# Edge stage of a fused graph-network kernel: running sums kept in PSUM, products and picks moved between engines

## The chip, the cores and the metric

The kernel runs on one core of one Trainium2 chip. The metric is device time in microseconds of one execution, the median of several runs. The core has TensorE (PE), VectorE (DVE), ScalarE (ACT), GpSimd (POOL) and SyncE (SP), which run their own instruction streams and meet only at semaphores.

## What is computed

Four layers in a row on 1250 nodes of 512 features: a segment mean, a mixture of experts with two of eight experts for each row, a message-passing layer over 40000 edges, and a second mixture of experts. The change touches the edges of the third layer only. Cut to that:

```python
h = edge_feats
for W in (W_mlp1, W_mlp2, W_mlp3):
    h = SILU_2MOM * silu(h @ W / sqrt(W.shape[0]))
w1, w2, w3, w4 = split(h @ W_mlp4 / sqrt(64), 4, axis=-1)     # 128 each
s0, s1 = x0[sender], x1[sender]                                # gathered rows
y0, y1 = edge_attrs[:, 0:1], edge_attrs[:, 1:4]
p1 = w1 * s0 * y0
p2 = (w2 * s0)[:, :, None] * y1[:, None, :]
p3 = w3[:, :, None] * s1 * y0[:, None, :]
p4 = w4 * einsum('eum,em->eu', s1, y1) / sqrt(3)
msg0 = segment_sum(concat([p1, p4]), receiver)
msg1 = segment_sum(concat([p2, p3]), receiver)
```

## The kernel before

The edges lie sorted by receiver, padded to `NTILE` = 352 tiles of 128 edges; a tile's receivers lie in one window of `WN` = 32 nodes. Four tiles (`Q`) make a step, so there are `STEPS` = 88 steps. A step's four tiles come from four separate quarters of the edges, and each owns one quarter of the 128 partitions of the sum (32 nodes). The edge stage runs from about 853 to 1500 us of the span.

In each step these things happen.

- GpSimd gathers the senders' rows, one indirect DMA for each tile (line 1950), into a ring of `NGAT` = 8 tiles. For the fourth tile of each step it also makes the two products of the `s0` part (`products_of`, line 1939), from a copy of the weights in SBUF, because it can't read PSUM.
- TensorE makes the edge weights (`weights_of`, line 1735: four fp32 products 64x128 by 64x512, two for each pair of tiles) into the four banks `tp_bank`. There is one such bank for each tile, so a pair of banks can be written again only when VectorE has made its messages.
- The small MLP on the edge features runs one batch of eight tiles ahead. Its products (`mlp_product`, lines 1689, 1695, 1702) and ScalarE's functions (`mlp_function`, lines 1324, 1328, 1332, 1336) are put into two gaps of each step by a fixed list, `mlp_gaps`: layer 2 and layer 3 in the first and second gap of an even step, layer 0 (every other time) and layer 1 in the gaps of an odd one. TensorE waits before each such product for the function before it.
- ScalarE makes the picks of the next step (`picks_of`, line 1392): one-hot of the receiver (a bf16 tile `hot`, made by VectorE for four steps at once, line 1015) times one of the four edge attributes, 16 activations 128x32 each. It also copies the fourth tile's weights out of PSUM (`copy_weights`, line 1400).
- VectorE makes the messages, one pair of tiles at a time (`messages_of`): line 1030 for the `s0` products (two tiles for the first pair, one for the second), line 1034 for the `s1` products (1536 values a partition).
- TensorE sums a step up (`sum_up`): with the picks as the stationary operand, four products of 512 columns for the plain attribute (c = 0, line 1749) into the first half of `sum_pair` and twelve of 256 columns for the other three (line 1752) into the second half. Each half is one PSUM bank. The sum of a step starts afresh (`start=True`).
- VectorE closes the step (`close`, line 1048): run_sum[s] = run_sum[s-1] * g_same[s] + sum_pair, in one operation on 1024 values a partition. `g_same` is 1 where the window goes on and 0 where a new one begins. `sum_up` of the next step waits for that.
- SyncE stores each run_sum, one of a ring of three, to DRAM (line 2140), from where the finished windows are gathered after the stage.

TensorE's order in iteration s is: weights of s, MLP gap one, `sum_up(s-1)`, MLP gap two. VectorE's is: hot (every fourth step), messages of s (first pair, second pair), `close(s-1)`. ScalarE's is: copy of the weights of s, MLP gap one, half of the picks of s+1, MLP gap two, the other half. The messages of step s wait for the weights (`p_tp`), the gathered rows and `sum_up(s-2)`, whose message buffer they take.

## Time and profile before

| | us |
|---|---|
| median of 3 runs (1632.21 to 1638.76) | 1635.27 |
| the profiled execution | 1640.19 |
| its span | 1638.4 |

Engine busy time over the whole span, by the page: PE 87%, DVE 73%, ACT 62%, POOL 61%. TensorE's clock was at its full level for 0.93 of the span on the mean. All times of single rows come from this one profiled execution. In a row of a timeline the first number is the start, the second the time from the start of its first instruction to the end of its last; "xN" counts them, and an fp32 product stands as two records. An arrow in brackets tells what ended the idle time before the row; "remote" there means an event that the profile can tie to no instruction. TensorE's starts are recorded, its ends are modelled.

### The profile page before, as it was taken

The page shows a single profiled execution, that of the slowest core. Times are in us where ns is not written, and L with a number is a line of the kernel's source. Part 1 is how long each engine was busy: PE and PEld are TensorE (multiplying, and loading weights), DVE is VectorE, ACT ScalarE, POOL GpSimd, SP SyncE. Part 2 cuts the span into 40 slices and gives each one's busy share as a digit, 9 for nine tenths or more (in the row PEclk, how much of TensorE's full clock was granted, in tenths as well). Part 3 has the DMA queues.
Part 4 walks back from the last instruction along what each step waited for, and adds up shares of the span by engine and source line. Part 5 has one row for each costly group of instructions (what it writes and reads, how often), then busy time and mean ns, then how long its engine had stood idle before and what let it go on. Part 6 is the DMA issues. An engine that isn't in the chain of part 4 may idle for free. (4 is left out here: it accounts for less than half of the span.)

```text
span 1638.4 us, 26142 instructions
## 1 busy us (share of the span) xinstructions
PE 1429.6 (87%) x8774; PEld 852.9 (52%) x8774; DVE 1201.2 (73%) x1457; ACT 1022.3 (62%) x2442; POOL 996.0 (61%) x850
## 2 busy tenths in 40 slices
PE   5938999999999999999488878878888887888999
PEld 3626658874888488848253323333333332334787
DVE  7887649972999299929556777877778777785665
ACT  6347548863888288828166666766667666673433
POOL 4155768888888888878425656665666666663000
PEclk9759999999999999999798989888889889989999
DMA  9255592786547677351546767666667667764421
GB/s 322 113 224 168 157 351 30 249 313 198 173 151 284 185 254 255 98 180 18 145 166 193 218 220 214 216 212 208 213 219 224 217 209 230 214 218 162 153 97 59
DMA packets 91614, 316.66 MB, mean 193 GB/s; under 512 B 23754, under 2 KB 25988, under 8 KB 80859
## 3 DMA queue, kind: packets, MB, share of 16 engines
q1 hardware_dynamic: 45832, 202.57, 33.2%
q0 software_dynamic: 45648, 112.41, 26.6%
q8 instruction: 71, 1.16, 0.3%
q14 instruction: 63, 0.52, 0.1%
HBM read 378.96 MB, written 77.16 MB: 278 GB/s over the span
## 5 line engine op out<-in xcount | busy, mean ns | idle before, releaser
L1903 POOL DMA_INDIRECT sorted_edges<-arena x320 | 483.8, 1512 | 111.9 <-issue 97.6
L1950 POOL DMA_INDIRECT arena<-node_table,arena x352 | 337.7, 959 | 273.3 <-DVE arena L1034 164.9
L905 DVE TENSOR_TENSOR weights_hl<-arena,weights_hl 128x1024 fp32r<-128x1024 f32 x342 | 405.1, 1222 | 62.9 <-ACT weights_hl L1234 55.7
L1234 ACT ACTIVATE weights_hl<-arena 128x1024 fp32r<-128x1024 f32 x342 | 351.8, 1059 | 46.9 <-PE pair L1596 45.9
L1392 ACT ACTIVATE arena<-arena 128x32 f32<-128x32 bf16 x1408 | 359.1, 343 | 2.1 <-DVE arena L1015 2.1
L1596 PE MATMUL pair<-weights_hl,rows_hl 128*128 128x512 f32 x1368 | 326.2, 396 | 4.6 <-ACT weights_hl L1234 3.0
L1034 DVE TENSOR_TENSOR arena<-pair,arena 128x1536 f32<-128x1536 f32 x176 | 307.6, 1748 | 0.0
L1596 PEld LDWEIGHTS pair<-weights_hl,rows_hl 128*128 128x128 f32 x1368 | 251.9, 189 | 70.2 <-DVE weights_hl L905 10.1
L1735 PE MATMUL pair<-arena 64*128 64x512 f32 x704 | 193.1, 622 | 17.4 <-issue 9.1
L1048 DVE SCALAR_TENSOR_TENSOR arena<-arena,pair 128x1024 f32<-128x1024 f32 x88 | 112.4, 1278 | 128.8 <-remote 97.9
L1596 PE MATMUL pair<-weights_hl,hidden_hl 128*128 128x512 f32 x684 | 165.7, 395 | 0.0
L1752 PE MATMUL pair<-arena 128*32 128x256 f32 x2112 | 159.4, 443 | 0.0
L1752 PEld LDWEIGHTS pair<-arena 128*32 128x32 f32 x2112 | 82.1, 128 | 110.7 <-issue 90.0
L1596 PEld LDWEIGHTS pair<-weights_hl,hidden_hl 128*128 128x128 f32 x684 | 125.0, 188 | 25.5
L1749 PE MATMUL pair<-arena 128*32 128x512 f32 x704 | 115.2, 731 | 24.4 <-DVE arena L1048 22.9
L1030 DVE TENSOR_TENSOR arena<-pair,arena 128x512 f32<-128x512 f32 (+1 forms) x176 | 96.9, 551 | 31.0 <-DMA arena<-node_table,arena 9.6
L924 DVE TENSOR_TENSOR arena<-pair,arena 128x512 f32<-128x512 f32 x69 | 47.3, 685 | 95.8 <-PE pair L1633 59.7
L1735 PEld LDWEIGHTS pair<-arena 64*128 64x128 f32 x704 | 64.2, 189 | 96.1 <-issue 93.7
L1702 PE MATMUL pair<-arena 64*64 64x256 f32 x704 | 64.1, 435 | 49.1 <-ACT arena L1328 43.9
L1272 ACT ACTIVATE arena<-pair 128x512 f32<-128x512 f32 x69 | 41.4, 599 | 95.6 <-PE pair L1633 81.9
L1328 ACT ACTIVATE arena<-pair 128x512 f32<-128x512 f32 x44 | 26.3, 597 | 102.3 <-remote 68.8
L1336 ACT ACTIVATE arena<-pair 128x512 f32<-128x512 f32 x44 | 26.2, 596 | 97.3 <-remote 69.1
(287 smaller groups left out, 1622.4 us busy)
## 6 DMA issues: line engine op xcount, KB each, us to landing
arena<-in_w SPq DMA_DIRECT2D x73, 2048.0 KB
arena<-in_w SPq DMA_DIRECT2D x85, 1024.0 KB
sums<-arena SPq DMA_DIRECT2D x88, 512.0 KB
other_down<-in_w SPq DMA_DIRECT2D x8, 1024.0 KB
arena<-in_v SPq DMA_DIRECT2D x16, 512.0 KB, 4.2
pair_rows<-arena SPq DMA_DIRECT2D x1, 5934.0 KB
arena<-pair_rows SPq DMA_DIRECT2D x23, 256.0 KB
arena<-node_table,arena POOLq DMA_INDIRECT x352
```

The costliest lines, as they stand in the source:

```text
L905: v.tensor_tensor(out=part[s][:, 1], in0=by_chunk(n)[4], in1=part[s][:, 0].bitcast(F32), op=ALU.subtract).then_inc(v_low, 1)
L1030: v.tensor_tensor(out=m[:, 0:n, 0:2], in0=weights[:, 0:n, :, 1], in1=rows_in[:, 0:n, 0:1].to_broadcast([128, n, 2, MUL]), op=ALU.mult)
L1034: v.tensor_tensor(out=m[:, :, 2:8].rearrange("p t b u -> p t (b u)"), in0=weights[:, :, :, 0].rearrange("p t w u -> p (t w) u").unsqueeze( ...
L1048: v.scalar_tensor_tensor(out=run_sum[s % NSUM], in0=run_sum[(s - 1) % NSUM], scalar=g_same[:, s:s + 1], in1=sum_pair[:, :], op0=ALU.mult, ...
L1234: a.activation(out=part[s][:, 0], in_=cols, func=ACT.Copy).then_inc(a_high, 1)
L1392: done = a.activation(out=picks[s % NPICK][:, j, c], in_=hot[s // HOT_STEPS % NHOT][:, :, s % HOT_STEPS, j], func=ACT.Copy, scale=recs[:, ...
L1596: mm = pe.matmul(out=bank[:, :], lhsT=st[:, a], rhs=part[s][:, w, half * 512:(half + 1) * 512], start=begins and (a, w) == (0, 0), stop=en ...
L1735: pe.matmul(out=tp_bank[(i + h) % Q], lhsT=act3[batch % 2][p, k * 128:(k + 1) * 128], rhs=m4_sb[p], start=True, stop=True).then_inc(p_tp, 1)
L1749: mm = pe.matmul(out=bank, lhsT=pick, rhs=m[:, 1:5], start=True, stop=True, skip_group_check=True)
L1752: mm = pe.matmul(out=bank.rearrange("p (b u) -> p b u", b=4)[:, c - 1:4:4 - c], lhsT=pick, rhs=m[:, 0:c + 5:c + 4], start=c == 1, stop=Tru ...
L1903: g.indirect_dma_start(out=sorted_edges, out_offset=bass.IndirectOffsetOnAxis(ap=slot_i[:, j:j + 1], axis=0), in_=er[:, j, :], in_offset=N ...
L1950: g.indirect_dma_start(out=row, out_offset=None, in_=table, in_offset=bass.IndirectOffsetOnAxis(ap=senders[:, i:i + 1], axis=0)).then_inc( ...
```

## The change

The running sums stay in PSUM. `sum_up` begins afresh only in step 0 and adds onto what is there in all others. After the products of c = 0 it counts a new semaphore, `p_plain`, so that the first bank can be taken while the second is still being summed. `close` moves from VectorE to ScalarE and becomes four activations of 128x512: for each half, a copy into `run_sum` (counted in `a_out`) and, but for the last step, a rescaling in place by `g_same` of the next step (counted in `a_kept`). `sum_up(s)` waits for `a_kept` of each half before it writes there; it no longer waits for VectorE's close.

VectorE makes the picks of three of the four tiles in one operation (`VPICK` = 3, 128x384 values), and both pairs' `s0` products in full, so GpSimd's products and the copy of the weights go away. ScalarE makes the picks of the fourth tile only, in four activations. ScalarE's order becomes: MLP gap one, picks of s, `close(s-1)`, MLP gap two. VectorE's becomes: hot, picks of s, messages of s. The picks are made in their own step and no longer one ahead on ScalarE.

```diff
-NGAT, NSUM, NPICK, NHOT, HOT_STEPS = 8, 3, 3, 2, 4
+NGAT, NSUM, NPICK, NHOT, HOT_STEPS, VPICK = 8, 3, 3, 2, 4, 3
...
 # VectorE
@@ messages_of @@
-                n = 2 - h
                 weights = tp[:, :].rearrange("p (t w v u) -> p t w v u", t=2, w=2, v=2)
-                v.tensor_tensor(out=m[:, 0:n, 0:2], in0=weights[:, 0:n, :, 1],
-                                in1=rows_in[:, 0:n, 0:1].to_broadcast([128, n, 2, MUL]), op=ALU.mult)
-                if h:
-                    v.wait_ge(a_wcopy, s + 1)
+                v.tensor_tensor(out=m[:, :, 0:2], in0=weights[:, :, :, 1],
+                                in1=rows_in[:, :, 0:1].to_broadcast([128, 2, 2, MUL]), op=ALU.mult)
...
-            def close(s):
-                v.wait_ge(p_sum, s + 1)
-                v.wait_ge(v_sum, s + 1)
-                if s >= NSUM:
-                    v.wait_ge(d_sum[s % NSUM], 16 * (s // NSUM))
-                if s == NSUM - 1:
-                    v.wait_ge(d_zero, 32)
-                v.scalar_tensor_tensor(out=run_sum[s % NSUM], in0=run_sum[(s - 1) % NSUM], scalar=g_same[:, s:s + 1],
-                                       in1=sum_pair[:, :], op0=ALU.mult, op1=ALU.add).then_inc(v_sum, 1)
+            def picks_of(s):
+                v.wait_ge(v_hot, s // HOT_STEPS + 1)
+                if s >= NPICK:
+                    v.wait_ge(p_sum, s - NPICK + 1)
+                v.tensor_tensor(out=picks[s % NPICK][:, 0:VPICK],
+                                in0=hot[s // HOT_STEPS % NHOT][:, :, s % HOT_STEPS, 0:VPICK].rearrange(
+                                    "p n j -> p j n").unsqueeze(2).to_broadcast([128, VPICK, 4, WN]),
+                                in1=by_step[:, s, 0:VPICK, 2:6].unsqueeze(3).to_broadcast([128, VPICK, 4, WN]),
+                                op=ALU.mult).then_inc(v_pick, 1)
...
-            for s in range(STEPS + 1):
+            for s in range(STEPS):
                 if s % HOT_STEPS == 0 and s + HOT_STEPS < STEPS:
                     hot_of(s // HOT_STEPS + 1)
-                if s < STEPS:
-                    messages_of(s, 0)
-                    messages_of(s, 1)
-                if s:
-                    close(s - 1)
+                picks_of(s)
+                messages_of(s, 0)
+                messages_of(s, 1)
...
 # ScalarE
-                for j in (2 * h, 2 * h + 1):
+                for j in range(VPICK, Q):
                     for c in range(4):
...
-            def copy_weights(s):
...
+            def close(s):
+                if s >= NSUM:
+                    a.wait_ge(d_sum[s % NSUM], 16 * (s // NSUM))
+                if s == NSUM - 1:
+                    a.wait_ge(d_zero, 32)
+                for h, ready in enumerate((p_plain, p_sum)):
+                    half = slice(512 * h, 512 * (h + 1))
+                    a.wait_ge(ready, s + 1)
+                    a.activation(out=run_sum[s % NSUM][:, half], in_=sum_pair[:, half], func=ACT.Copy).then_inc(a_out, 1)
+                    if s + 1 < STEPS:
+                        a.activation(out=sum_pair[:, half], in_=sum_pair[:, half], func=ACT.Copy,
+                                     scale=g_same[:, s + 1:s + 2]).then_inc(a_kept, 1)
+            for s in range(STEPS + 1):
+                if s < STEPS:
+                    for r, layer in mlp_gaps[s][0]:
+                        mlp_function(r, layer)
+                    picks_of(s)
+                if s:
+                    close(s - 1)
+                if s < STEPS:
+                    for r, layer in mlp_gaps[s][1]:
+                        mlp_function(r, layer)
...
 # TensorE, sum_up
-                pe.wait_ge(g_msg, s + 1)
-                pe.wait_ge(a_pick, 2 * (s + 1))
-                pe.wait_ge(v_sum, s + 1)
+                pe.wait_ge(v_pick, s + 1)
+                pe.wait_ge(a_pick, s + 1)
                 for c in range(4):
+                    if s and c < 2:
+                        pe.wait_ge(a_kept, 2 * s - 1 + c)
...
-                            mm = pe.matmul(out=bank, lhsT=pick, rhs=m[:, 1:5], start=True, stop=True,
+                            mm = pe.matmul(out=bank, lhsT=pick, rhs=m[:, 1:5], start=s == 0, stop=True,
...
-                                           rhs=m[:, 0:c + 5:c + 4], start=c == 1, stop=True, skip_group_check=True)
+                                           rhs=m[:, 0:c + 5:c + 4], start=s == 0 and c == 1, stop=True,
+                                           skip_group_check=True)
+                    if c == 0:
+                        mm.then_inc(p_plain, 1)
...
 # GpSimd
-            def products_of(s):
...
-            for i in range(NGAT):
+            for i in range(NTILE):
                 gather(i)
...
 # SyncE
             for i in range(STEPS - 1):
-                s.wait_ge(v_sum, i + 2)
+                s.wait_ge(a_out, 2 * (i + 1))
                 s.dma_start(out=sums[i * NP:(i + 1) * NP], in_=run_sum[i % NSUM]).then_inc(d_sum[i % NSUM], 16)
```

After the stage, TensorE's first transposes of the sums wait for `a_out` in place of VectorE's last close.

## Rows read from the trace of the kernel before

**Rows 1.** page part 2: granted TensorE clock in 40 slices of the span
```profile
PEclk9759999999999999999798989888889889989999
```

**Rows 2.** stretches: busy time of each engine, PEclk, DMA share, GB/s
```profile
853.00:1500.00 647.00, 529.35 (x4547) 204.71 (x4547) 496.80 (x460) 431.31 (x1611) 396.49 (x435) 0.89 0.68 213
...
1000.30:1007.10 6.80, 5.39 (x40) 1.69 (x40) 5.31 (x6) 5.21 (x19) 2.68 (x4) 0.52 0.57 186
1024.20:1027.60 3.40, 2.46 (x16) 0.90 (x20) 3.40 (x5) 3.40 (x15) 0.07 (x1) 0.54 0.49 204
```

**Rows 3.** groups by line and shape, 870 to 1500 us
```profile
L1392 ACT ACTIVATE arena<-arena 128x32 f32<-128x32 bf16 x1363 | 347.8, 343 | 0.0
...
L1034 DVE TENSOR_TENSOR arena<-pair,arena 128x1536 f32<-128x1536 f32 x172 | 300.6, 1748 | 0.0
...
L1048 DVE SCALAR_TENSOR_TENSOR arena<-arena,pair 128x1024 f32<-128x1024 f32 x87 | 111.2, 1278 | 122.4 <-remote 91.4 <-PE pair L1752 30.9
...
L1400 ACT ACTIVATE edge_weights<-pair 128x256 f32<-128x256 f32 x86 | 31.4, 366 | 2.5 <-PE pair L1735 2.5
...
L1336 ACT ACTIVATE arena<-pair 128x512 f32<-128x512 f32 x42 | 25.0, 596 | 96.4 <-remote 69.1 <-PE pair L1702 27.3
...
L1015 DVE TENSOR_TENSOR arena<-arena 128x512 bf16<-128x512 bf16 x20 | 8.4, 422 | 0.0
```

**Rows 4.** timeline of a clean step: start, us, engine, line, count, idle before
```profile
984.87 1.89 PE L1735 MATMUL pair<-arena 64*128 64x512 f32 x8
985.39 1.28 DVE L1048 SCALAR_TENSOR_TENSOR arena<-arena,pair 128x1024 f32<-128x1024 f32 x1 [1.12 <-PE pair L1752]
...
986.58 0.68 DVE L1030 TENSOR_TENSOR arena<-pair,arena 128x512 f32<-128x512 f32 x1
986.69 0.66 PE L1702 MATMUL pair<-arena 64*64 64x256 f32 x8
...
987.18 1.75 DVE L1034 TENSOR_TENSOR arena<-pair,arena 128x1536 f32<-128x1536 f32 x1
987.28 1.06 PE L1749 MATMUL pair<-arena 128*32 128x512 f32 x8
...
988.85 0.41 DVE L1030 TENSOR_TENSOR arena<-pair,arena 128x256 f32<-128x256 f32 x1
989.18 1.75 DVE L1034 TENSOR_TENSOR arena<-pair,arena 128x1536 f32<-128x1536 f32 x1
...
990.16 2.04 PE L1735 MATMUL pair<-arena 64*128 64x512 f32 x8
...
990.85 1.27 DVE L1048 SCALAR_TENSOR_TENSOR arena<-arena,pair 128x1024 f32<-128x1024 f32 x1
```

**Rows 5.** timeline of the next stretch, in which all three engines stop
```profile
993.12 1.50 PE L1752 MATMUL pair<-arena 128*32 128x256 f32 x24
...
994.04 2.05 ACT L1392 ACTIVATE arena<-arena 128x32 f32<-128x32 bf16 x8
...
994.89 1.75 DVE L1034 TENSOR_TENSOR arena<-pair,arena 128x1536 f32<-128x1536 f32 x1
...
999.59 1.28 DVE L1048 SCALAR_TENSOR_TENSOR arena<-arena,pair 128x1024 f32<-128x1024 f32 x1 [2.96 <-remote]
...
1001.06 0.60 ACT L1328 ACTIVATE arena<-pair 128x512 f32<-128x512 f32 x1 [4.97 <-remote]
...
1001.71 1.13 PE L1702 MATMUL pair<-arena 64*64 64x256 f32 x8 [3.80 <-ACT arena L1328]
```

**Rows 6.** waits, 870 to 1500 us: us in total, times, longest
```profile
DVE arena L1048 <- remote: 91.4, 31, 4.5
...
PE pair L1702 <- ACT arena L1328: 43.4, 13, 4.1
...
PE pair L1689 <- ACT arena L1336: 25.4, 7, 3.8
PE pair L1749 <- DVE arena L1048: 22.9, 10, 3.3
```

More of the change, by code:

```diff
@@ L392, in program @@
         g_packed, v_sumrow = sem("records_packed"), sem("sum_rows_known")
-        v_sum, v_hot, v_msg = (sem(n) for n in ("summed_up", "hot_made", "messages_made"))
-        a_pick, a_mlp = sem("picks_made"), sem("mlp_activated")
-        a_wcopy, g_msg = sem("edge_weights_copied"), sem("fourth_tile_products")
+        v_blank, v_hot, v_msg = (sem(n) for n in ("zero_rows_made", "hot_made", "messages_made"))
+        a_pick, v_pick, a_mlp = sem("last_tile_picks"), sem("first_tiles_picks"), sem("mlp_activated")
+        a_out, a_kept = sem("sums_copied_out"), sem("sums_kept")
         p_prod, p_tp, p_sum = sem("mlp_product"), sem("edge_weights"), sem("step_summed")
+        p_plain = sem("step_first_half")
         a_p4, p_sums_T, a_sums_T, p_extra, v_extra, v_ehot, p_o, v_o = (sem(n) for n in (
@@ L1013, in hot_of @@
                 if g >= NHOT:
-                    v.wait_ge(a_pick, 2 * (g - NHOT + 1) * HOT_STEPS)
+                    v.wait_ge(a_pick, (g - NHOT + 1) * HOT_STEPS)
+                    v.wait_ge(v_pick, (g - NHOT + 1) * HOT_STEPS)
                 v.tensor_tensor(out=hot[g % NHOT].rearrange("p n s j -> p n (s j)"), in0=node_of,
@@ L1394, in picks_of @@
                 done.then_inc(a_pick, 1)
-            def copy_weights(s):
-                a.wait_ge(p_tp, (s + 1) * Q)
-                if s >= 2:
-                    a.wait_ge(g_msg, s - 1)
-                a.activation(out=w_copy[s % 2].rearrange("p (w u) -> p w u", w=2), in_=tp_bank[Q - 1].rearrange("p (w v u) -> p w v u", w=2, v=2)[:, :, 1], func=ACT.Copy).then_inc(a_wcopy, 1)
-            for h in range(2):
-                picks_of(0, h)
-            for s, gap in enumerate(mlp_gaps):
-                copy_weights(s)
-                for h in range(2):
-                    for r, layer in gap[h]:
-                        mlp_function(r, layer)
-                    if s + 1 < STEPS:
-                        picks_of(s + 1, h)
+            def close(s):
[13 more added lines that the diff above has]
+                    for r, layer in mlp_gaps[s][0]:
+                        mlp_function(r, layer)
+                    picks_of(s)
[4 more added lines that the diff above has]
+                        mlp_function(r, layer)
             def split_in(e):
@@ L1429, in scalar @@
             a.wait_ge(p_sum, STEPS)
-            a.wait_ge(v_sum, STEPS + 1)
+            a.wait_ge(a_out, 2 * STEPS)
             for u in range(NT + 1):
@@ L1778, in tensor @@
             pe.wait_ge(v_msg, NTILE)
-            pe.wait_ge(v_sum, STEPS + 1)
+            pe.wait_ge(a_out, 2 * STEPS)
             def turn_sums(u):
@@ L1929, in gpsimd @@
                           ).then_inc(g_packed, 1)
-            def products_of(s):
-                i = s * Q + Q - 1
-                g.wait_ge(a_wcopy, s + 1)
-                g.wait_ge(d_gat[i % NGAT], 16 * (i // NGAT + 1))
-                if s >= 2:
-                    g.wait_ge(p_sum, s - 1)
-                g.tensor_tensor(out=msg_pair[s % 2 * 2 + 1][:, 1, 0:2],
-                                in0=w_copy[s % 2].rearrange("p (w u) -> p w u", w=2),
-                                in1=gat_pair[i % NGAT // 2][:, 1, 0:1].to_broadcast([128, 2, MUL]), op=ALU.mult
-                                ).then_inc(g_msg, 1)
             def gather(i):
@@ L1958, in gpsimd @@
             g.wait_ge(g_packed, 6)
-            for i in range(NGAT):
+            for i in range(NTILE):
                 gather(i)
-            for s in range(STEPS + 1):
-                for i in range(s * Q + NGAT, s * Q + NGAT + Q):
-                    if i < NTILE:
-                        gather(i)
-                    if i % Q == 1 and s < STEPS:
-                        products_of(s)
             g.wait_ge(v_sumrow, 1)
```

13 lines of the change are left out of this document (4 added, 9 removed).

## The prediction

> **What bounds the kernel now.** I read the clock first. It is full through the experts' stage and falls to 0.8 or 0.9 in each slice from the middle of the span on, which is the edge stage [rows 1]. The stretch from 853 to 1500 us holds that stage: 647 us for 88 steps, 7.35 us a step, with VectorE busy 497, TensorE 529, ScalarE 431 and GpSimd 396, at a mean clock of 0.89 [rows 2]. No engine is full on the mean, so the stage has phases, and the timeline has to tell them apart.
>
> In a clean step VectorE has no idle time: close, `s0` products, `s1` products, and again for the second pair, from one close at 985.39 to the next at 990.85, 5.46 us [rows 4]. Every fourth step adds the hot tile of 0.42 [rows 3]; taking off the 0.09 by which neighbouring operations overlap here, that is 0.08 a step, so 5.54. TensorE is nearly as full: from the weights at 984.87 to the next at 990.16 it needs 5.29, with an MLP product in the first gap whose start lies 0.59 before the sum's [rows 4]. That gap is so filled in half of the steps; in the others it holds a shorter product or none, so TensorE needs between 4.70 and 5.29 there. With 4.85 for those, my estimate is 5.07 on the mean. VectorE bounds a clean step, TensorE is half a microsecond behind.
>
> Then all stops. TensorE's last product of a sum ends at 994.62 by its row, VectorE is free at 996.64 and ScalarE at 996.09, yet close starts at 999.59, ScalarE's MLP function at 1001.06, and TensorE's next product, which waits for that function, at 1001.71 [rows 5]. By the code close waits for the sum, its own predecessor and a store three steps old, and the function only for TensorE's products. What both have in common is a completion of TensorE, so I read "remote" as TensorE's counts coming late, though its recorded starts went on. I call this a hold. It comes 31 times, about every third step, 91.4 us of VectorE's waits, 2.95 each [rows 6]. Behind a hold the clock is at its lower level, 1.2 GHz: 0.52 over 6.8 us behind this one, 0.54 over 3.4 us behind the next [rows 2]. There TensorE's work takes twice as long and it alone bounds. So three steps of some 22 us are: two bound by VectorE, one hold, one step bound by TensorE at half rate. Why TensorE holds, no row says, and nothing in the change is aimed at it.
>
> **VectorE's part.** Close goes: its start to that of the next operation is 1.19. The second `s0` product becomes like the first: from 0.33 between starts to 0.60, plus 0.27 [rows 4]. The picks, 128x384, are new. Nearest are the `s0` products of 256 and 512 values, 0.41 and 0.68 [rows 4]; halfway is 0.55, and 0.46 with the overlap off. The bounds are these two rows less 0.09, 0.32 and 0.59. It reads SBUF where they read PSUM, and strided bf16, which could move it either way, so I stay in the middle. VectorE then needs 5.46 - 1.19 + 0.27 + 0.46 = 5.00, with the hot tile 5.08. It sheds 0.46 of 5.54.
>
> **TensorE's part.** It does the same products. Adding in PSUM in place of overwriting should cost nothing, since the stream of columns is the same; no row shows it apart. At 5.07 plus a hand-over it becomes the bound or shares it, because the banks of the weights are single: a pair is written only when VectorE is done with it, and VectorE goes on only when it is written. I add 0.13 for those and take 5.20 a clean step, 0.34 less than 5.54. The bounds are VectorE's full 0.46 and 0.10 (if each step costs TensorE 5.29 and 0.15 of hand-over). This pays where VectorE bounds now, two steps in three or 58: 20 us, bounds 6 and 27. In the half-rate third I count nothing.
>
> **One more count of TensorE.** `p_plain` is counted once a step. No row here shows what a count costs by itself, so the sum takes nothing for it. The Trainium skill ("TensorE: Matmul & The Clock Gate", section "The cost: per-tile semaphore tail") says that increments on completion go one after the other, at 26.3 ns each. By that page 88 of them are an estimated 2.3 us, and the forecast would be 1616 in place of 1614. No run here shows it.
>
> **ScalarE's part.** A step now holds 16 picks at 2.05/8 (4.1), the copy of weights 0.37 and the MLP functions, 0.95 on the mean by their 0.60: 5.4 [rows 3, 5]. After: 4 picks (1.0), the functions (0.95) and four 128x512 activations. The two copies are like the MLP function's form, 0.60 each [rows 3]. The rescaling reads and writes PSUM, which no row has; between 0.37, the copy of 256 columns, and twice 0.60, I take 0.60 by the row of equal size and source. That makes 2.4 and 4.4 in all, 0.8 less than TensorE's 5.2: hidden. Its order is the matter. Behind `p_sum` come a copy and a rescaling (1.2), then the function of gap two, and TensorE wants that function before its next gap one, after its own gap two (0.59) and the weights (1.8) [rows 4]. 1.2 + 0.6 with 0.1 for each semaphore is 2.0 against 2.4: covered by 0.4 in a clean step. If that cover is gone (a rescaling over 1.0), TensorE waits for the rest. The rescaled banks are wanted later still. The picks now have to be ready in their own step, yet both engines make them a whole step of TensorE's before `sum_up(s)`.
>
> **Behind a hold** the order decides more. Ten times TensorE's sum waits for VectorE's close, 2.3 each [rows 6]. There the rescaling takes close's place: between 1.6 gained, if the plain half had been counted before the hold (close's 1.28 and its hand-over go), and 0.4. I take 1.0, ten times: 10 us gained. Twenty times TensorE waits for a function of ScalarE (13 and 7) [rows 6], before which ScalarE now does one half (1.2) or both (2.4). In the row shown the function could start only 1.47 after close [rows 5], which covers the one half and not the other; at some holds there is less cover. I take 0.5 lost, twenty times: 10 us. Net 0, bounds 16 gained (1.6 ten times, nothing lost) and 18 lost (0.4 ten times against 1.1 twenty times).
>
> **GpSimd and the queues.** Its products go (one a step), and with them the gathers' wait behind them, so the gathers are issued a little sooner. GpSimd was busy 396 of 647 us [rows 2], so nothing is gained. SyncE's stores are issued a copy later; a buffer is taken again three steps, some 15 us, on. I count 0 for both. What would go wrong is a store not landed, which now would block ScalarE instead of VectorE.
>
> **The end.** TensorE's transposes waited for a close of 1.28; one copy of 0.60 takes its place: 0.7 less.
>
> **The sum.** Against the profiled execution: 1640.2 - 20 - 0 - 1 = 1619. It stands 4.9 over the median shown, so in the median 1635.3 - 21 = 1614.
>
> **The rivals.**
> ScalarE's queue behind the holds decides, and the kernel is slower. The plain half's count is held too, both halves lie before the function, and the restart costs 18 us as bounded above. The later restart also leaves the clock down longer: stretches at half rate are 3.4 or 6.8 us [rows 2], and if ten of the short ones become long, each loses half of 3.4, 17 us. With the 21 gained that is 1649. It decides from 0.7 us lost at a hold on (21 over 30). For it speaks that TensorE does wait for the function at twenty holds; against it the 1.47 of cover and the ten holds that gain. The Trainium skill (same page, section "What's actually happening") says that activity releases the throttle and idleness brings it back; the low stretches behind both holds agree.
>
> TensorE is the bound already: only 6 of the 20 us come, with 1 for the end 1628, no change. For it speaks that TensorE is full in rows 4; against it that it then waits for VectorE now and then.
>
> Holds get rarer. If they come by what all engines issue, the stage's 11600 instructions (132 a step) [rows 2] fall by ten a step (nine of ScalarE's, one of GpSimd's), 8% fewer holds, 2.4. Each costs 2.95 and some 2.6 of clock: 13 us, so 1601. If TensorE's waits for VectorE's close caused them, they vanish: 91 us and the half of 142 us at half rate (0.11 of clock over 647 us, doubled), 1452.
>
> The change doesn't relieve: the in-place rescaling costs twice 0.60, ScalarE needs 5.6 and the mentioned cover goes. Clean steps get 0.1 longer and nothing is gained: 1644.
>
> **How the numbers follow.** Forecast 0.42 (1605 to 1624), rarer holds 0.14, none 0.02, TensorE bound already 0.19, ScalarE behind the holds 0.18, slow rescaling 0.05. 0.5% is 8 us, about what can be told from no change here. Faster 0.42 + 0.14 + 0.02 = 0.58, same 0.19, slower 0.18 + 0.05 = 0.23. Faster and slower cases hold most of it, so the range goes from 1592 to 1650; the forecast's own is 1605 to 1624.
>
> **What would show it.** Clean steps of 5.2 on TensorE with no idle time, and on VectorE small waits for the weights: right. VectorE full at 5.5: the picks cost about 0.9. Holds about every third step, each followed by low clock: right; another count of them is the third rival. ScalarE's function of gap two starting over 1.5 us after TensorE's late count, and more low clock: the first rival. A rescaling row over 1.0: the last.

## The result, and the profile after

The changed kernel is slower: 1663.09 us (1660.61 to 1667.43), against 1634.57 us for the kernel before on the same chip, a ratio of 1.0176 (1.016 to 1.0191). The forecast was 1614 with a range to 1650. The runs below were made on other chips, where the kernel before takes 1611 to 1614 us and once 1634; the change, run again on one of them, takes 1.0205 (1.017 to 1.024) of its time. So every ratio below is to the kernel before in the same set of runs.

The stretch of the edge stage comes first, over 680 us; its line answers to the first of [rows 2]. TensorE's granted clock, which [rows 1] showed by slices, is 0.90 in it. This is a mean of two levels, 1.0 and 0.5: about a fifth of the stretch ran at the lower one. (The 0.93 given for the kernel before is such a mean too, and not the share of time at the full level.)

```profile
850.00:1530.00 680.00, 536.87 (x4571) 202.76 (x4572) 473.96 (x458) 357.71 (x848) 340.76 (x346) 0.90 0.65 203
```

TensorE's sums now run from 852.7 to 1523.0 us, where they ran from 859.6 to 1499.0. That is 30.9 us more for the same 88 steps, of which 6.9 come back by an earlier start and 1.6 at the end: 22.4, the difference of the spans (1660.8 and 1638.4). VectorE, ScalarE and GpSimd are all busy for less time in the longer stage. What grew is waiting.

The groups of 870 to 1520 us, by line and shape, answer to [rows 3]: count, then busy time and mean ns, then the idle time before with what ended it. L1044 is VectorE's picks, L1402 ScalarE's copy out, L1404 its rescaling in place.

```profile
L1944 POOL DMA_INDIRECT arena<-node_table,arena x333 | 328.6, 987 | 314.3 <-DVE arena L1032 228.9 <-issue 85.4
L1032 DVE TENSOR_TENSOR arena<-pair,arena 128x1536 f32<-128x1536 f32 x170 | 297.0, 1747 | 0.0
L1030 DVE TENSOR_TENSOR arena<-pair,arena 128x512 f32<-128x512 f32 x170 | 116.4, 684 | 190.6 <-PE pair L1740 104.5 <-remote 86.1
L1404 ACT ACTIVATE pair<-pair,arena 128x512 f32<-128x512 f32 x171 | 112.7, 659 | 0.0
L1402 ACT ACTIVATE arena<-pair 128x512 f32<-128x512 f32 x171 | 101.5, 594 | 206.1 <-remote 138.8 <-PE pair L1758 46.0 <-PE pair L1755 20.8
...
L1044 DVE TENSOR_TENSOR arena<-arena 128x384 f32<-128x384 bf16 x84 | 70.6, 840 | 0.0
```

The picks took 0.84 each, not 0.55; the rescaling 0.66, not 0.60. The last column tells more. VectorE had 122.4 us of idle time, nearly all before close [rows 3]. Now it has 190.6, all before an `s0` product, and over half of that is waiting for TensorE's weights, not for a late count. The waits of the same stretch, answering to [rows 6] (us in total, times, longest):

```profile
ACT arena L1402 <- remote: 138.8, 44, 6.0
DVE arena L1030 <- PE pair L1740: 104.5, 38, 3.9
DVE arena L1030 <- remote: 86.1, 25, 3.7
...
PE pair L1694 <- ACT arena L1333: 77.2, 20, 4.5
...
PE pair L1707 <- ACT arena L1325: 25.3, 19, 4.7
```

One hold in the timeline answers to [rows 5] (start, us, what, idle time before):

```profile
1009.07 0.60 ACT L1402 ACTIVATE arena<-pair 128x512 f32<-128x512 f32 x1 [4.71 <-remote]
1009.41 0.69 DVE L1030 TENSOR_TENSOR arena<-pair,arena 128x512 f32<-128x512 f32 x1 [3.68 <-remote]
1009.56 0.66 ACT L1404 ACTIVATE pair<-pair,arena 128x512 f32<-128x512 f32 x1
...
1010.13 0.60 ACT L1333 ACTIVATE arena<-pair 128x512 f32<-128x512 f32 x1
...
1010.78 0.48 PE L1694 MATMUL pair<-arena 128*128 128x128 f32 x1 [4.53 <-ACT arena L1333]
...
1011.19 1.94 PE L1755 MATMUL pair<-arena 128*32 128x512 f32 x8
...
1012.04 0.95 POOL L1944 DMA_INDIRECT arena<-node_table,arena  x1 [4.27 <-DVE arena L1032]
...
1012.90 2.79 PE L1758 MATMUL pair<-arena 128*32 128x256 f32 x24
...
1018.13 0.69 DVE L1030 TENSOR_TENSOR arena<-pair,arena 128x512 f32<-128x512 f32 x1 [3.34 <-PE pair L1740]
```

TensorE's late count releases ScalarE at 1009.07 and VectorE at 1009.41. ScalarE makes one half of close before the MLP function (1010.13), and TensorE starts 0.65 after that. From then it runs at half rate, at a granted clock of 0.50 from 1010 to 1015: the plain sum takes 1.94 (1.06 in a clean step of this kernel), the other sums 2.79 (1.48). VectorE finishes its two pairs and picks, and from 1014.8 has nothing to do for 3.3 us, since close isn't its work any more and the weights that it needs next are not made.

I sorted the steps of each profiled stream from the trace, by whether a count of TensorE's sum came over 2.5 us late in a step (hold), else whether its clock was low in it (half rate). This is my own reckoning, used again below: number of steps, mean length, VectorE's mean idle time, in us.

```
            clean             hold              half rate         87 steps
before      31 x 5.80 (0.24)  28 x 9.37 (3.69)  28 x 7.00 (1.31)  638.2
after       41 x 6.48 (1.02)  23 x 9.13 (3.73)  23 x 8.43 (3.04)  669.5
```

Holds became rarer, every fourth step in place of every third. A half-rate step became 1.4 us longer, and a second step with idle time appeared in each round. That second step runs at full clock, so it stands under "clean": these steps went from 5.80 us with 0.24 idle to 6.48 with 1.02.

### The profile page after: what moved, and what is told of

Same layout as the page of the kernel before. It is cut to its first block, busy times and chain, and to the rows that moved or that the text cites. A ratio compares the mean times of both kernels' runs of the same rounds, so it can differ in the third digit from the quotient of the medians.

```text
span 1660.8 us, 24925 instructions
## 1 busy us (share of the span) xinstructions
PE 1435.8 (86%) x8774; PEld 849.4 (51%) x8774; DVE 1186.1 (71%) x1457; ACT 940.8 (57%) x1648; POOL 928.3 (56%) x762
## 4 chain that ended last, share of the span: by engine, by line
PE 33%; POOL 25%; issue 12%; ACT 9%; DVE 9%; another core or an unknown queue 8%; DMA 4%; DVEq 0%; SPq 0%; ACTq 0%; POOLq 0%
POOL sorted_edges L1912 22%; PE pair L1758 5%; PE pair L1755 4%; PE pair L1601 4%; PE pair L1740 4%; ACT pair L1404 3%; PE pair L1851 3%; PE pair L1862 3%; DVE arena L1032 2%; DMA node_sums<-arena 2%; POOL node_sums L1922 2%; PE pair L1707 2%; ACT arena L1389 1%; PE pair L1638 1%
## 5 line engine op out<-in xcount | busy, mean ns | idle before, releaser
L1944 POOL DMA_INDIRECT arena<-node_table,arena x352 | 347.0, 986 | 361.5 <-DVE arena L1032 236.6
L1912 POOL DMA_INDIRECT sorted_edges<-arena x320 | 470.0, 1469 | 114.5 <-issue 100.2
L1030 DVE TENSOR_TENSOR arena<-pair,arena 128x512 f32<-128x512 f32 x176 | 120.4, 684 | 206.1 <-PE pair L1740 111.1
L1402 ACT ACTIVATE arena<-pair 128x512 f32<-128x512 f32 x176 | 104.5, 594 | 215.3 <-remote 144.4
L1758 PE MATMUL pair<-arena 128*32 128x256 f32 x2112 | 163.0, 429 | 4.4 <-issue 3.5
L1740 PEld LDWEIGHTS pair<-arena 64*128 64x128 f32 x704 | 60.7, 189 | 116.9 <-issue 90.5
L924 DVE TENSOR_TENSOR arena<-pair,arena 128x512 f32<-128x512 f32 x69 | 47.3, 685 | 98.3 <-PE pair L1638 47.0
L1404 ACT ACTIVATE pair<-pair,arena 128x512 f32<-128x512 f32 x174 | 114.6, 659 | 0.0
L1269 ACT ACTIVATE arena<-pair 128x512 f32<-128x512 f32 x69 | 41.3, 599 | 98.5 <-PE pair L1638 76.8
L1389 ACT ACTIVATE arena<-arena 128x32 f32<-128x32 bf16 x352 | 94.5, 344 | 0.0
L1638 PE MATMUL pair<-arena 128*64 128x512 f32 x352 | 87.1, 603 | 0.3 <-DMA arena<-in_w 0.3
```

Source lines behind the costliest of these rows:

```text
L1030: v.tensor_tensor(out=m[:, :, 0:2], in0=weights[:, :, :, 1], in1=rows_in[:, :, 0:1].to_broadcast([128, 2, 2, MUL]), op=ALU.mult)
L1389: done = a.activation(out=picks[s % NPICK][:, j, c], in_=hot[s // HOT_STEPS % NHOT][:, :, s % HOT_STEPS, j], func=ACT.Copy, scale=recs[:, ...
L1404: a.activation(out=sum_pair[:, half], in_=sum_pair[:, half], func=ACT.Copy, scale=g_same[:, s + 1:s + 2]).then_inc(a_kept, 1)
L1740: pe.matmul(out=tp_bank[(i + h) % Q], lhsT=act3[batch % 2][p, k * 128:(k + 1) * 128], rhs=m4_sb[p], start=True, stop=True).then_inc(p_tp, 1)
L1758: mm = pe.matmul(out=bank.rearrange("p (b u) -> p b u", b=4)[:, c - 1:4:4 - c], lhsT=pick, rhs=m[:, 0:c + 5:c + 4], start=s == 0 and c == ...
L1912: g.indirect_dma_start(out=sorted_edges, out_offset=bass.IndirectOffsetOnAxis(ap=slot_i[:, j:j + 1], axis=0), in_=er[:, j, :], in_offset=N ...
```

## The experiments

### Where holds come from

The kernel before, with one thing taken from its gathers each time. `b_nogather` issues none after the first eight.

```diff
             def gather(i):
...
+                    return
```

> The kernel before without the gathers of tiles 8 to 351 (their messages are made from the rows of the first eight, so this part of the computation is left out). If TensorE's late counts come from the traffic of the gathers or from GpSimd's work on them: no holds of 4 to 6 us are left, VectorE's 91 us of waits on them go and the clock stays up, so the edge stage takes about 88 x 5.6 = 493 us in place of 638 and the kernel about 1490. If they come from TensorE's own work or counts: 28 holds as before, 1635 within 10 us.

1479.09 us (one execution, like the other three runs of this section), 0.918 of the time before (1610.79). No count came late, the clock never fell in the steady part, and a step was 5.53 us with VectorE full: 450.0 of the 450 us from 870 to 1320.

`b_small` gathers the same number of rows, 64 bytes of each in place of 2048.

```diff
-                g.indirect_dma_start(out=row, out_offset=None, in_=table,
+                few = 512 if i < NGAT else 16
+                g.indirect_dma_start(out=row[:, 0:few], out_offset=None, in_=table.rearrange("n (a c) -> (n a) c", c=few),
```

> The kernel before with the gathers of tiles 8 to 351 fetching 16 values a row in place of 512 (the rest of a row keeps what the first eight tiles brought; that part of the computation is left out). GpSimd issues as many gathers with as many rows, but a 32nd of the bytes. If the holds come from GpSimd's issuing or from the number of rows: 25 to 35 holds as before and the time of the kernel before within 1%. If they come from the bytes moved into SBUF: no holds, as without any gathers, a step of 5.5 us and 0.92 of the time of the kernel before.

1603.02 us, 0.993 of 1613.73, with 36 holds. The bytes are not the cause.

`b_spload` moves the full bytes by plain loads of 128 rows, which SyncE issues.

```diff
 # SyncE
+                for t in range((i + 2) * Q, (i + 3) * Q):
+                    if t < NTILE:
+                        load_tile(t)
```

> The kernel before with each gather replaced by a plain load of 128 neighbouring rows of the same table, issued by SyncE on its own queue (the rows aren't the senders' rows then; that part of the computation is changed). The same bytes reach the same buffers under the same waits, but GpSimd issues nothing. If the holds come from the bytes: still some 28 holds of 4 to 6 us. If they come from GpSimd's indirect DMAs: none, a step of 5.5 to 5.6 us, 0.92 of the time of the kernel before.

1507.87 us, 0.934, no hold, a step of 5.78. The stretches 870 to 1320 us of the kernel before and of this one (busy of PE, PEld, DVE, ACT, POOL; clock, DMA share, GB/s):

```profile
870.00:1320.00 450.00, 368.97 (x3199) 142.34 (x3199) 345.60 (x321) 307.08 (x1147) 278.93 (x305) 0.89 0.69 215
```

```profile
870.00:1320.00 450.00, 416.44 (x4047) 162.29 (x4051) 431.80 (x409) 397.79 (x1457) 56.44 (x77) 1.00 0.80 272
```

More bytes per us, and a full clock. So holds come with GpSimd's indirect DMAs, not with traffic. Whether it takes their being indirect, or only their being issued by GpSimd, is not told apart: no run has GpSimd issue plain loads. `b_once` counted the weights once a pair, 176 counts of TensorE fewer.

```diff
-                              start=True, stop=True).then_inc(p_tp, 1)
+                               start=True, stop=True)
+                mm.then_inc(p_tp, 1) if h else None
```

> The kernel before, with TensorE counting the edge weights once for each pair of tiles in place of once for each tile: five counts a step in place of seven. If the holds come from TensorE's counts piling up: they get rarer by about 5/7, 20 in place of 28, each worth some 5.5 us, so about 1590. If not: 28 holds, 1635 within 5 us.

1614.06 us against 1610.79 (1607.12 to 1616.00), 34 holds in place of 28: nothing gained, and counts piling up are not the cause. The Trainium skill ("TensorE: Matmul & The Clock Gate", section "The cost: per-tile semaphore tail") would make it an estimated 4.6 us less; this run doesn't show them.

### ScalarE's queue

`a_fnfirst` puts the function of gap two between the two halves of close.

```diff
                 for h, ready in enumerate((p_plain, p_sum)):
                     half = slice(512 * h, 512 * (h + 1))
+                    if h:
+                        for r, layer in between:
+                            mlp_function(r, layer)
```

> The changed kernel, with one difference in ScalarE's order: in a step's close, the MLP function of gap two stands ahead of the second half's copy and rescaling, not behind it. Theory A (ScalarE's queue behind the holds makes the change slow): in the changed kernel the function starts 1.06 us later than TensorE's late count allows, at 20 holds or more, and the following step then runs at half rate from a later start; taking 1.2 us off at each of 23 holds gives 23 x 1.2 = 28 us at most, some 1638 us. Theory B (VectorE's picks at 0.84 and its single-buffered weights make it slow): the function was not in anyone's way, 1663 within 5 us. Theory C (TensorE's late counts alone set the pace): 1663, with as many holds.

1.0173 (1.012 to 1.0225). `a_norescale` leaves the rescaling out, so sums of closed windows are carried on.

```diff
-                        a.activation(out=sum_pair[:, half], in_=sum_pair[:, half], func=ACT.Copy,
-                                     scale=g_same[:, s + 1:s + 2]).then_inc(a_kept, 1)
```

> The changed kernel without the two rescalings of a step (sums of closed windows are then carried on, which part of the computation is left out); TensorE waits for the two copies in their place. Theory A (ScalarE's queue): 1.3 us less of ScalarE's work a step, half of it between TensorE's late count and the MLP function, so a hold is left 0.66 us or more earlier, 23 times, and clean steps lose any wait on it: 1.005 to 1.01 of the kernel before. Theory C (the holds and VectorE set the pace, ScalarE is never late): 1.018 of the kernel before, no change.

1.014 (1.0097 to 1.0182). `a_fnnores` does both.

> The changed kernel with both taken from ScalarE's queue: the MLP function of the second gap ahead of the close's second half, and no rescaling in place (windows that have closed are carried on in the sums, so this part of the result is left out). Each alone gave ratios of 1.017 and 1.014 against 1.018 to 1.020 of the change. Theory A (the queue is the whole loss): the two add up and the half-rate step is back at the 7.0 us of the kernel before, ratio 1.000 or below. Theory C (the rest comes from VectorE, which now has nothing to do while TensorE sums at half rate, since the closes that it did then are gone and the banks of the weights are single): half-rate steps stay at 7.5 us or more and the ratio at 1.010.

1.015 (1.0086 to 1.0213). They don't add up. In `a_fnfirst` and `a_fnnores` the second idle step goes (clean steps 5.64 and 5.67) and more holds come (29 in each), so most of the gain is taken back. ScalarE's queue is worth some 0.5% of the 2% lost, clear of noise only in `a_norescale`, whose four executions all lie under the six of the change on the same chip. The half-rate steps of these two stay at 7.5 to 7.9. `a_vpick2` moved one tile's picks from VectorE to ScalarE.

```diff
-NGAT, NSUM, NPICK, NHOT, HOT_STEPS, VPICK = 8, 3, 3, 2, 4, 3
+NGAT, NSUM, NPICK, NHOT, HOT_STEPS, VPICK = 8, 3, 3, 2, 4, 2
```

> The changed kernel with VectorE making the picks of two tiles (128x256 values) and ScalarE those of the other two (8 activations in place of 4). Theory B (the picks' 0.84 us on VectorE): the operation falls to about 0.58, 0.26 less a step on VectorE, which is without idle time in about half of the 88 steps: 11 to 23 us less, 1640 to 1652. Theory A (ScalarE's queue): one more us of ScalarE's work stands before each close, so the restart behind a hold doesn't get better, and clean steps may get worse: 1663 to 1680.

1.0351 (1.0309 to 1.0394). Taking work off VectorE brought nothing here, but the same edit puts four more activations before each close on ScalarE, so it doesn't clear the picks by itself. `a_light` below relieves VectorE without that. `after_again` is the change itself, run beside `a_norescale`.

> The changed kernel once more, beside the others of this group on one chip, because the kernel before took 1611 us on the chip of the last group and 1635 on the first. Both theories: the ratio to the kernel before stays at 1.018 within 0.005 whatever this chip's level is. If the ratio itself moves by more than 0.01, comparisons across groups say nothing about small edits.

1.0205 (1.017 to 1.024).

### The change without gathers

`a_spload` is the change with SyncE's plain loads, as in `b_spload` (the rows are not the senders').

> The changed kernel with the same loads as in the run in which SyncE's plain loads of 128 neighbouring rows took the place of the kernel before's gathers (its rows are not the senders'): no indirect DMA runs in the stream, so no hold should come, and what is left is the clean step of the change. That run of the kernel before had 0.934 of the time before, 5.78 us a step. Theory A (the clean part of the prediction stands and the whole loss is behind the holds): the changed kernel is then faster than the kernel before in the same surroundings, a step of 5.65 us, some 11 us less in all, ratio 0.927. Theory B (the change loses in clean running as well, VectorE's picks at 0.84 us having taken what its closes gave back, and ScalarE's queue costing in every step): a step of 5.9 to 6.1 us, ratio 0.940 to 0.950.

1466.6 us, 0.908 (0.9048 to 0.9113), where `b_spload` stood at 0.934. The stretch as above:

```profile
870.00:1320.00 450.00, 438.51 (x4348) 170.20 (x4340) 448.86 (x437) 334.28 (x812) 0.00 (x0) 1.00 0.85 292
```

A step is 5.40, VectorE is full and TensorE nearly (438.5 of 450). Of the 0.38 to `b_spload`'s 5.78, some 0.2 is that kernel's own wait for the loads:

```profile
DVE arena L1030 <- DMA arena<-node_table: 15.5, 24, 1.0
```

Against the 5.53 of `b_nogather`, where VectorE is full too, the change gains 0.13. So in clean running it does relieve, and the loss appears only where GpSimd's gathers run.

### GpSimd's part

`a_gpsimd` gives the plain products of each step's last tile back to GpSimd, with ScalarE's copy of the weights.

```diff
-                v.tensor_tensor(out=m[:, :, 0:2], in0=weights[:, :, :, 1],
+                n = 2 - h
+                v.tensor_tensor(out=m[:, 0:n, 0:2], in0=weights[:, 0:n, :, 1],
...
+            def products_of(s):
...
+                    if i % Q == 1 and s < STEPS:
+                        products_of(s)
```

> The changed kernel with one part undone: GpSimd makes the plain products of each step's last tile again, from ScalarE's copy of its weights. VectorE's step falls by some 0.3 us (5.63 to 5.3), ScalarE's grows by the copy, 0.37 us, ahead of its picks and close. Theory A (ScalarE's queue behind holds is what loses, VectorE mostly waits): the copy adds 0.37 us to some 46 held and half-rate steps, VectorE's relief counts in some 20 full steps: within 0.5% of the changed kernel, ratio to the kernel before 1.016 to 1.025. Theory B (VectorE's load loses the time): 0.3 us in 87 steps, 26 us less, ratio 1.004. A third reading (GpSimd's free run of gathers makes the holds' pattern): the pattern goes back to three steps a hold, 28 holds or more.

0.9793 (0.974 to 0.9845), 1578.61 us against 1614.24: 2% better than the kernel before and 4% better than the change at its 1.0205 on another chip. Neither theory A nor theory B had it; the third reading had named the gathers, and no time. `a_ffg` adds the order of `a_fnfirst`.

> The same with the MLP function of the second gap put ahead of the close's second half as well. With that order alone the changed kernel had 34 full steps of 5.64 us, 29 holds and 24 half-rate steps of 7.9 us, ratio 1.017. Theory A: the function is out of ScalarE's queue, so VectorE's relief now counts in the 34 full steps, 10 us less, less what the copy of the weights adds behind holds (0.37 in 24 half-rate steps, 9 us): ratio 1.017, no change. Theory B: 26 us less, ratio 1.001.

0.9729 (0.9663 to 0.9795). Four runs take the part apart. `a_light` has VectorE's relief alone: `n = 2 if s < 2 else 2 - h`, and nobody makes the products.

> The changed kernel with VectorE's plain products of each step's last tile left out and made by nobody (from the third step on that part of the messages is stale); GpSimd only gathers, ScalarE has no copy. VectorE's step falls by 0.27 us. Theory V (VectorE's load at this point decides, since it sets how much slack each late count meets): ratio 0.98. Theories P and S: only the full steps gain, 0.27 us in some 20 to 40 steps, 5 to 10 us: ratio 1.010 to 1.018.

1.0227 (1.0186 to 1.0268): the relief brings nothing. `a_copy` has ScalarE's copy and the wait for it alone.

> The changed kernel, whole, with ScalarE's copy of the last tile's weights put back (nobody reads the copy) and VectorE's second pair waiting for it, as in the run with GpSimd's products. It adds 0.37 us to ScalarE's queue. Theory S (the copy sets ScalarE's order: it now waits for the step's weights before picks and close, and late counts meet it there): ratio 0.985. Theories P and V: slower than the changed kernel by 0.37 us in some 45 held and half-rate steps, ratio 1.025 to 1.03.

1.0206 (1.0154 to 1.0257): nothing. `a_dummy` has GpSimd's instruction alone, on values that nobody uses.

```diff
+            def between_gathers(s):
+                i = s * Q + Q - 1
+                g.wait_ge(p_tp, (s + 1) * Q)
+                g.wait_ge(d_gat[i % NGAT], 16 * (i // NGAT + 1))
+                if s >= 2:
+                    g.wait_ge(p_sum, s - 1)
+                g.wait_ge(v_insub, s + 1)
+                g.tensor_tensor(out=w_copy[s % 2].rearrange("p (w u) -> p w u", w=2),
...
+                    if i % Q == 1 and s < STEPS:
+                        between_gathers(s)
```

> The changed kernel, whole, with one more instruction on GpSimd: where the kernel before had its products, between the second and the third gather of each step, it multiplies a 128x256 block that nobody uses, behind the same waits. Theory P (the spacing of the gathers decides how often and how long counts are late): most of the gain of the run with GpSimd's products comes back, ratio to the kernel before 0.98 to 0.99, and holds that stop VectorE fall from 25 to about 10. Theories V (VectorE's load) and S (ScalarE's copy and the wait for it): no change from the changed kernel, 1.018 to 1.025.

0.9719 (0.9682 to 0.9756), 1567.37 us. An instruction without use makes the changed kernel 4.8% faster than its 1.0205, and it moves no load off any engine. VectorE was stopped by late counts 7 times, near the 10 that theory P expected. The waits of `a_dummy`, 870 to 1520 us:

```profile
ACT arena L1404 <- remote: 98.2, 40, 3.4
...
DVE arena L1032 <- PE pair L1743: 41.2, 60, 2.4
DVE arena L1032 <- remote: 20.2, 7, 4.0
```

ScalarE still meets 40 late counts, but the longest is 3.4 in place of 6.0, and VectorE is stopped by them 7 times in place of 25. GpSimd is now busy for 410 of 550 us, where it was for 282. From 870 to 1420 us, the kernel with the instruction first, the change after it:

```profile
L1960 POOL DMA_INDIRECT arena<-node_table,arena x334 | 325.1, 973 | 132.8 <-issue 73.7 <-DVE arena L1034 59.0 <-DMA arena<-node_table,arena 0.2
L1951 POOL TENSOR_TENSOR edge_weights<-arena 128x256 f32<-128x256 bf16 x85 | 85.3, 1004 | 4.9 <-DMA arena<-node_table,arena 3.3
```

```profile
L1944 POOL DMA_INDIRECT arena<-node_table,arena x285 | 281.8, 989 | 269.7 <-DVE arena L1032 196.6 <-issue 73.1
```

In the change GpSimd issues four to eight gathers back to back, then stands for VectorE, which stands for the count: 3.5 us on the mean (196.6 in 56 times), 4.3 at the longest. With the instruction, one for every four gathers, it issues more gathers in the same time and stands far less. `a_waits` keeps only the instruction's three waits, `a_short` only an instruction, of 128x32 values and without these waits.

```diff
+                g.tensor_tensor(out=w_copy[s % 2][:, 0:32], in0=local_dst[:, 0:32], in1=local_dst[:, 0:32], op=ALU.mult
```

> The changed kernel, whole, with GpSimd waiting between the second and the third gather of each step for what the products waited for (the step's weights, the landing of its last tile's gather, the sum two steps back), and no instruction there. Theory W (a wait paces the gathers: GpSimd can't run ahead of landings): ratio near the 0.972 of the run with waits and instruction. Theory I (the instruction does it, by the time it takes or by what it is): no change from the changed kernel, 1.018 to 1.023.

> The changed kernel, whole, with a multiplication of 128x32 values that nobody uses on GpSimd between the second and the third gather of each step, an eighth of the width of the one that took 1.00 us, and without its waits. Theory I with the kind of instruction as the cause (any instruction that is no gather, between two of them, breaks the run of descriptors): 0.975 or below, since it takes less of GpSimd's time. Theory I with the time as the cause (GpSimd must be kept from issuing its gathers back to back): part of the gain, 0.99 to 1.01. Theory W: no change, 1.018 to 1.023.

`a_waits` had 1.0089 (1.0066 to 1.0113), `a_short` 1.0052 (1.0032 to 1.0072), on a chip like the one where the change itself had 1.0176.

```profile
L1946 POOL TENSOR_TENSOR edge_weights<-arena 128x32 f32<-128x32 bf16 x74 | 37.7, 509 | 1.4
```

Waits alone bring 0.9%, 0.51 us of instruction 1.2%, 1.00 us with the waits 4.8%. So neither waits nor just any instruction does it; the time that GpSimd is kept from its next gather seems to, out of proportion. `b_vprod` does this part of the change alone in the kernel before.

```diff
-                n = 2 - h
+                n = 2
...
-                copy_weights(s)
...
-                        products_of(s)
```

> The kernel before with this part of the change alone: VectorE makes all plain products, ScalarE's copy of the weights and GpSimd's products are gone, GpSimd only gathers. VectorE's step grows by 0.27 us (24 us in all, ratio 1.014, if VectorE's load is all that counts). Theory P: the free run of gathers costs here as it did in the change, 50 us or more, ratio 1.03 to 1.05. Theory S or V: 1.010 to 1.018.

1.0154 (1.0119 to 1.0189). This doesn't settle whether the gathers cost here: VectorE's added 0.27 us a step was expected to give 1.014 by itself, and theory P, with 1.03 to 1.05, missed. That the products' removal costs through the gathers is shown in the changed kernel only, by `a_dummy`, `a_light` and `a_copy`.

My reckoning of steps, as above:

```
            clean             hold              half rate         87 steps
a_fnfirst   34 x 5.64 (0.25)  29 x 9.22 (3.79)  24 x 7.88 (2.44)  648.6
a_fnnores   36 x 5.67 (0.26)  29 x 9.05 (3.62)  22 x 7.54 (2.12)  632.2
a_spload    85 x 5.40 (0.01)   0                 2 x 5.93 (0.59)  470.8
b_spload    86 x 5.78 (0.23)   0                 1 x 7.10 (1.32)  503.8
a_gpsimd    38 x 6.05 (0.40)  33 x 7.21 (1.64)  16 x 6.86 (1.29)  577.6
a_dummy     50 x 6.00 (0.38)  28 x 7.28 (1.35)   9 x 7.07 (1.58)  567.4
a_short     33 x 5.63 (0.20)  32 x 9.10 (3.65)  22 x 7.66 (2.27)  645.2
a_waits     42 x 6.01 (0.54)  23 x 9.21 (3.81)  22 x 8.47 (3.09)  650.4
b_vprod     34 x 5.88 (0.06)  27 x 9.19 (3.28)  26 x 7.75 (1.87)  649.4
```

Holds don't get fewer with the long instruction (28 and 33, against 23); a step with one gets 1.9 us shorter and a half-rate step becomes rare.

**What the traces say of the gap.** The kernel before has GpSimd's products in the same place, 0.74 us each, and its holds still cost 9.37. The difference from 1.00 is small, and yet the traces tell the two apart. I took each gap between two gathers that GpSimd's other instruction fills while a count of TensorE's sum is over 1.2 us late. In `a_dummy`, `a_gpsimd` and `a_ffg` 75 such gaps were over 1.05 us from the end of one gather to the start of the next. In all 75 the count came within 1.1 us of the end of the gather before the gap. The gap of the kernel before is 0.91, that of `a_short` 0.5 to 0.9: of 59, the count came within 1.3 us in 3, and in the others behind further gathers. In the change it comes a median of 1.2 us after the last gather of a run, usually of eight. So a count that is held came out about 1 us after a gather had ended if no other had begun, and 0.91 just misses that. The holds show it by how late their counts are (those over 2.5 us), as a median: 4.7 us before, 5.5 in the change, 4.7 in `a_short`, 3.3 in `a_gpsimd`, 2.8 in `a_dummy`. This is a reading of traces. It is not without exceptions (of 12 gaps of 0.95 to 1.05 in `a_dummy` the count missed 3; in `a_gpsimd` and `a_ffg` the count came within 1.3 us in 10 of 31 gaps of 0.91), and no run sets the width of the gap alone.

The gap is longer where VectorE's picks lie beside the instruction. In `a_dummy` the instruction took 1.01 us beside them (85 times) and 0.65 otherwise (3 times), the picks 1.06 beside it and 0.84 otherwise. VectorE's picks from 870 to 1320 us:

```profile
L1046 DVE TENSOR_TENSOR arena<-arena 128x384 f32<-128x384 bf16 x68 | 72.1, 1061 | 0.0
```

**What stays open.** No run has the long instruction without waits, or the change's instruction in the kernel before. And how a gather comes to delay TensorE's counts, no row shows.

## Why the prediction was wrong

**GpSimd and the queues: the step that failed.** It took the products away from GpSimd, saw that GpSimd had time to spare, and counted 0 with no bound on the loss side. `a_gpsimd` gives them back and stands at 0.9793, 4% under the change and about where the forecast lay (0.987). `a_dummy` gets as much from an unused instruction in their place, and neither VectorE's relief (`a_light`) nor ScalarE's copy (`a_copy`) brings any of it. So this term was worth 4% of the time, against the 1.3% hoped for from all others. In the kernel before, `b_vprod` loses 1.5% by the same removal, which VectorE's added work may account for. GpSimd's busy time was the wrong thing to read. Its instruction stream decides when gathers are issued, and the holds come with the gathers: `a_gpsimd` has no fewer of them (33), but their counts are late by 3.3 us, as a median, in place of 5.5. The prediction had said that no row tells why TensorE holds, and still priced the edit of the engine that, as the runs show, brings the holds.

**VectorE's clean step, mis-sized.** It forecast 5.08, TensorE being the bound at 5.20. In `a_spload` VectorE is full at 5.40, 0.32 over the forecast: the picks' 0.84 in place of 0.55 is nearly all of it. Of the 0.34 forecast for each clean step 0.13 came, against `b_nogather`. In 58 steps that is 8 us in place of 20, so without the loss this term alone would have given a half per cent, near the border of no change.

**TensorE.** Adding in PSUM costs nothing that shows: in a clean step of the change the plain sum takes 1.06, the other sums 1.48. What the added count once a step costs stays below what can be told here (`b_once`, with two fewer a step, gained nothing).

**The rescaling.** 0.66 against 0.60, inside the bounds. ScalarE's clean step was hidden, as said, where there are no gathers (`a_spload`, VectorE's idle time 0.01 a step). With gathers it was not in the step behind the half-rate one: moving the function took the clean steps from 6.48 to 5.64 (`a_fnfirst`).

**Behind a hold: net 0.** Wrong, with the rival's sign. The MLP function starts 1.06 behind close's first copy, where 0.5 on the mean had been added to an existing cover; TensorE's waits for L1333 and L1325 come to 102.5 us in 39 times, against 68.8 in 20 for both functions before [rows 6]. But this isn't the largest part: with function and rescaling both out of the way the ratio is still 1.015. What was also missed is VectorE. In the kernel before it did close while TensorE summed at half rate; now it waits for weights, 104.5 us. No run tests that by itself.

**The rivals.** ScalarE's queue behind holds, at 1649, had the sign and part of the mechanism (a half-rate step 1.4 us longer), with some 0.5% shown by the runs. Holds rarer came true in number, 23 for 28, and brought nothing, as each round got longer. TensorE as the bound fell: VectorE is. A rescaling of twice 0.60 fell.

## What to carry to other kernels

Where GpSimd issues indirect DMAs, as here, its other instructions can be spacing between them, even if the engine is half idle; price their removal by a run, not by busy time. An idle stretch that ends with "remote" on several engines at once needs its source found first: leave out the gathers for one run, then replace them by plain loads. And a helper operation that an engine does in a stretch bound by another (close at half rate) is likely free there; count a gain from moving it only for the other stretches. This last is argued from the waits, not shown by a run.

## What the runs showed of the hardware

- TensorE's counts come 4 to 6 us late in some steps while GpSimd issues indirect DMAs of 128 rows. 28 of 87 steps were hit, 36 with rows of 64 bytes (2.7 to 5.3 us late), none with no gathers, and none with SyncE's plain loads at 272 to 292 GB/s. The low clock goes with the holds: 0.89 on the mean with gathers, 1.00 without.
- An unused 1.00 us instruction on GpSimd for every four gathers made the changed kernel 4.8% faster, and 2.8% faster than the kernel before. While a count was late, each of 75 gaps of over 1.05 us between two gathers let it come within 1.1 us of the gather's end; of 59 gaps of at most 0.95 us in two other kernels, 3 let it come within 1.3.
- VectorE's product of 128x384 values from bf16, rearranged and broadcast operands took 0.84 us alone and 1.06 beside GpSimd's instruction (`a_dummy`); a plain 128x512 one that reads PSUM takes 0.68.
